# An attention and feed-forward chain on one core: GpSimd multiplies q by its inverse norms, VectorE norms k alone; x turned is copied with contiguous writes; other orders of the streams' steps

## The chip, the cores and the metric

The kernel runs on one core of one Trainium2 chip. The time is the device time of one execution in microseconds. For the kernel before it is 1014.93 us, the median of three runs (1014.56 to 1015.24). All times read from the trace come from one further execution that was profiled.

## The reference, cut to what matters

Input: x of 16 batches, 256 tokens, 128 channels, float32, and the weights. For each batch, an attention block is followed by two layers, each of local attention and a gated feed-forward:

```python
# attention block: 8 heads of 64 for q, one head of 64 for k and v
xn = layer_norm(layer_norm(x)) * norm_g;  q = l2norm(16 * heads(xn @ Wq)) * 4;  k = l2norm(xn @ Wk) * 4
x1 = x + layer_norm(layer_norm(softmax(q @ k.T) @ (xn @ Wv) @ Wout) * out_norm_g)
h = layer_norm(x1)
# each of 2 layers: 8 heads of 64, windows of 64 tokens that look one window back
q, k, v = split(shift_token(h) @ wqkv)                  # 512 columns each
q, k = l2norm(q) * q_scale, l2norm(k) * k_scale         # t / |t|, for each token and head
q, k = q * cos * s + rotate_half(q) * sin * s,  k * cos / s + rotate_half(k) * sin / s
h = h + local_attention(8 * q, k, v) @ wo               # softmax over masked scores
n = layer_norm(shift_token(h)) * ln_g + ln_b;  a, g = split(n @ w1 + b1)
h = h + (a * gelu(g)) @ w2 + b2
# after both layers
out = x1 + layer_norm(h)
```

shift_token moves the second half of the channels one token later. The rotary turn and the norm commute up to the norm's factor, so the kernel turns q and k first and multiplies by the inverse norms afterwards.

## The kernel before, in words

One batch is the unit. Four batches are in work at once, as four streams (s = 0 to 3), and four rounds (k) follow one another. Each stream has its own tiles in SBUF and two PSUM banks of 512 columns (BK). A batch's 256 tokens are two tiles (t) of 128 tokens on the partitions.

Every engine has a generator per stream that issues one step of that stream's work up to each `yield`. The order in which an engine goes through the streams is written out by hand: the string for the engine in `TURNS` has one digit per step, and the digit is the stream whose next step is issued (`run_streams`). A stream's own steps keep their order; the string only interleaves the streams. An engine runs its instructions in the order of issue, and the semaphores (`Signal`) between the engines hold a step back until its inputs are there. So a step that waits holds up every later step of that engine, whichever stream it belongs to.

The steps of one layer's attention, for one stream, with the lines of the profile:

- TensorE turns h (L858), ScalarE copies it to xT (L476), the shifted half of the channels one column later. TensorE projects q, k and v for both tiles (L962) from xT.
- For each tile and for q and k (part 0 and 1), ScalarE squares the projection (L485), VectorE multiplies it by the cosine and the sine tables (`rotary_products`, L713 and L716), GpSimd adds the two products into ta (L381), VectorE sums the squares by head (`squared_norms`, L721, L728), and GpSimd raises the 16 sums of q and k to the power -0.5 in one instruction (L385), which gives the inverse norms rn.
- VectorE multiplies q and then k in place in ta by rn (`normed_qk`, L735), 128 x 512 elements each. TensorE transposes q and then k (`turned_qk`, L858), ScalarE copies both (L497), and TensorE computes the scores over a mask (L983, L995).
- VectorE takes the negated maxima (L742), ScalarE the exponentials with their sums (L508), VectorE the reciprocals (L747), GpSimd the product of the probabilities with them (L392); then transposes (L1038), copies (L523, L528), the products with v (L1054, L1064) and the out projection (L879).

The feed-forward has a layer norm (VectorE, with a square root on GpSimd, L353), a transpose, the hidden products (L1094) with Gelu on ScalarE (L541), a product on VectorE (L812) and the second product (L1107). The attention block at the head of each round works on 9 inverse norms at a time (L368), uses no maxima, and has its exponentials at L452 and its sums and values at L891. Exponentials and Gelu lie in different function tables of ScalarE; changing from one to the other shows as an ACT_TABLE_LOAD in the trace.

At the start, SyncE issues the loads in one queue: x of stream 0, ident, norm_g, Wkv, Wq, then x of streams 1 to 3 and the rest. VectorE's first step of stream 0 scales the projection weights (L557, L558), then come the statistics of x (L600 to L620), a square root on GpSimd (L359) and the normed x (L613) that TensorE turns first.

Of the kernel before, what the change touches and what calls it, by code (L numbers as in the profile page):

```python
# [70 lines left out]
def sandwich_kernel(nc: bass.Bass, x, norm_g, Wq, Wkv, Wout, out_norm_g, wqkv, q_scale, k_scale, wo,  # L71
# [4 lines left out]
    with ExitStack() as ctx:  # L76
# [128 lines left out]
        qk_n = Signal("qk_normed", 3 + 2 * TILES * DEPTH)  # L205
# [44 lines left out]
        def half(e):  # L250
            return slice(64 * e, 64 * e + 64)
# [84 lines left out]
        def _(pool):  # L336
# [12 lines left out]
            def parts(s, k):  # L349
# [24 lines left out]
                def layer_attention(l):  # L374
                    for t in range(TILES):
                        j = l * TILES + t
                        for part in range(2):
                            yield
                            pool.wait_ge(qk_t[s], qk_t.at(k, part_at(l, t, part)))
                            this = slice(part * INNER, (part + 1) * INNER)  # L380
                            pool.tensor_tensor(t1[s][:, t, this], t1[s][:, t, this], t2[s][:, t, this],  # L381
                                               ALU.add).then_inc(qk_rot[s], 1)
                        yield
                        pool.wait_ge(ss_ready[s], ss_ready.at(k, TILES + j))
                        pool.tensor_tensor(rn[s][:, t, :], sm[s][:, t, :], halfpow[:, 0:2 * HEADS],  # L385
                                           ALU.pow).then_inc(rn_ready[s], 1)
                    for t in range(TILES):
# [23 lines left out]
        def _(act):  # L411
# [3 lines left out]
            def parts(s, k):  # L415
# [49 lines left out]
                def layer_attention(l):  # L465
# [85 lines left out]
        def _(dve):  # L551
# [37 lines left out]
            def parts(s, k):  # L589
# [39 lines left out]
                def attention_block():  # L629

                    if k == 0 and s == 0:
                        yield
                        scale_first_projections()
                    if k == 0:
                        yield
                        opening_stats(0)
                        yield
                        opening_normed(0)

# [64 lines left out]
                def layer_attention(l):  # L704
# [132 lines left out]
        def _(pe):  # L837
# [14 lines left out]
            def parts(s, k):  # L852
# [107 lines left out]
                def layer_attention(l):  # L960
# [157 lines left out]
def nothing():  # L1118
# [6 lines left out]
        "121002331020331002113223103220123100123301230121302302132013"  # L1125
    ),
    "gpsimd": (
        "0123001122330000000110101012112100212221233231103333322122030300332003111111202022001212113333303121"
        "2022330330021231132232330000000110010120120112222212131311032323232333130303200010111320210200112221"
        "1130302231321203030313232311323220303300101010110010122100221222110132322333232313033033200100311011"  # L1130
        "1002022112112332302232321303133032201011332223030300000110110110102120121231123202233331332223203030"
        "320001111131002020222211232310133323210333321323"
    ),
    "scalar": (
        "0001021121020023001313001230101112302010102201011223130210133020330032020030220001012120013013103310"
        "0311200212100311202110111131322132213102132122302330320331332222022102022313203333130303332132200110"
        "2333110020012210011001211100020301001201111322332111133122212332233022222331323021322100321330303303"
        "0333103101000001201011311003232230212023210330132212222211320110032101303232002320302100003123010001"
        "3133000103022120130221013211121122111111221322113032120322322232030332233323023313303303311313020321"
        "2112030101000120021312100330021001210013020012013112113211312112212033023203223223220122020100121333"  # L1140
        "3033103333033103033201302212110121021211200310210320323013221112332120312003332233203303012010012101"
        "2031000110130030003201311120213002213011112211221112210223033222323220322303232233132301331013033333"
        "0031331031220102102010003311030210021001001132010012201111321232132132312122223133222202320223231330"
        "2330113333033100333201232110100200001110021221003101023300132131231321123210122002002303333220002132"
        "3100100221031013000001103313311113231212011002110211111221333223322023230212303022223322332022132013"
        "0133330330331301021223001201000100211032210003002203030122122011322221133221111131221310212330203310"
        "323332223312113333331333232223333"
    ),
    "vector": (
        "0001213200301012112233320301100000102000020010000131001000012112103121110211201103212223112123113203"  # L1150
        "1221032003330223332332212300103132233330221000033023132101020030322311101032121101100012202120103121"
        "1120222321130113332030233332223230112213321230330113010330100330020010212231132131131030323223222323"
        "2223032301330130000200120100001011000200031211301020112112101222222213122321111311321023100222233330"
        "2321323333002333013331333202001310210120020111100231310021113100002222031010022232231111312100113202"
        "0323322332133000233211221000130100130103333011233223123121231211233322002222232131033030333030213301"
        "2300101001000011131002111110002031200201201111122222323211202011230232322223332320312333332001133033"
        "3311033102303010202010131103201110023211100002030120311011132223211220221213333232032222333220032121"
        "1133003333013012330210321201020010120112121133332002232223232013013303330303131000020012001001010100"
        "1102012311010101322112111013322122131212030223202333312312233312223302200330223333101030323012030100"
        "2100112122010113000023113010202210232233222213121212102223131313021302333330202303131333100133301232"  # L1160
        "121120332231132233223333"
    ),
    "tensor": (
        "0021012102003013101320103202101012101020100332130120103020320311002002111200312022311313001121232002"
        "3201331010220131302332121103013101233123032010110320230202202322132130011313302323323011020313312221"
        "2122001101202320110300201233031013320213131131312323012300221122312013230000230031233113021301033032"
        "0101203112010330123223223323203010321022023121210332001012013211002300201231301201302231301100021223"
        "0221013223233112120011013113302123023112032032331232000023323102023131030133121122131102013301302022"
        "1212132100330120230200230331013210030123121113013110023232013230232120002100211112102331032130303233"
        "0312323230112212210203210101323220130120333300312120312003120113323230303101001201211211032201031032"  # L1170
        "0220310022130132002301132212110113033221233003221332322301002011233013001121330213303131332031202102"
        "0123122310302101220032031013302013200211323212331013132223112031202231202101332320002031303311123031"
        "2211030023012012301223010220103301033012233103012331210213010202011003323232001011232102103101223010"
        "3103132031231210332201100110122131332213231030310223302310002021222302301232003213113301031321202102"
        "0123322310021012321331002200302233022323030113122021313113021030123303110012202331211322313233131123"
# [53 lines left out]
```

## Time and profile before

| | |
|---|---|
| median of 3 runs | 1014.93 us (1014.56 to 1015.24) |
| profiled execution | 1015.93 us, of which the span of the trace is 1014.1 us |
| TensorE matmuls | 943.4 us busy, 93% of the span |
| TensorE weight loads (beside matmuls) | 662.7 us |
| VectorE | 772.4 us, 76% |
| ScalarE | 766.8 us, 76% |
| GpSimd | 617.2 us, 61% |

The span runs from the first to the last instruction. Busy time counts an instruction from its start to its end; the ends of matmuls are modelled, so TensorE's busy time says that it had work, not that it ran at its peak. PE is TensorE, PEld its weight loads, DVE VectorE, ACT ScalarE, POOL GpSimd, SP SyncE. The names in a row are the program's tiles, output first, without the stream's number; ps is PSUM.

### The profile page before, as it was taken

The numbers are of one execution on the slowest core, as the hardware profiler recorded it, in microseconds if no ns is written. First come the engines' busy times: TensorE is split into PE (matmuls) and PEld (weight loads), VectorE is DVE, ScalarE is ACT, GpSimd is POOL, SyncE is SP. The second block draws the span as 40 slices with busy tenths as digits, with TensorE's granted clock in tenths as the row PEclk, the third lists the DMA queues.
The fourth block names the chain that finished last, engine by engine and source line by source line (L and its number), as shares of the span: only waits on it lengthen the run. The fifth ranks groups of instructions, "written<-read, shape, count | busy, mean of one in ns | idle before, by whom it ended". The sixth has DMA issues, their size and how long they took to land.

```text
span 1014.1 us, 24677 instructions
## 1 busy us (share of the span) xinstructions
PE 943.4 (93%) x9496; PEld 662.7 (65%) x9496; DVE 772.4 (76%) x2268; ACT 766.8 (76%) x2163; POOL 617.2 (61%) x479
## 2 busy tenths in 40 slices
PE   5999899999999999989899989999899999899996
PEld 3655677567766566757676557666676657576675
DVE  5387877987676887978764878796885788869876
ACT  4657687888666689799776578989886677698993
POOL 5237766885334676776631577587843465948861
PEclk9999999999999999999999999999999999999999
DMA  6001000000000000000000010000000001000000
GB/s 197 2 2 38 17 12 2 22 12 8 11 17 22 12 23 12 1 23 2 22 17 2 1 42 18 12 12 12 23 12 7 1 2 27 22 2 12 22 12 21
DMA packets 16374, 18.63 MB, mean 18 GB/s; under 512 B 4437, under 2 KB 11393, under 8 KB 16257
## 3 DMA queue, kind: packets, MB, share of 16 engines
q1 hardware_dynamic: 16257, 17.06, 6.4%
q8 instruction: 75, 1.23, 0.5%
q14 instruction: 42, 0.34, 0.1%
HBM read 6.56 MB, written 2.10 MB: 9 GB/s over the span
## 4 chain that ended last, share of the span: by engine, by line
PE 57%; ACT 26%; DVE 13%; issue 2%; POOL 0%; DMA 0%; SPq 0%; POOLq 0%; ACTq 0%; DVEq 0%
ACT ta L508 10%; PE ps L962 9%; PE ps L891 7%; PE ps L879 6%; PE ps L858 6%; PE ps L940 5%; PE ps L1094 5%; PE ps L1038 3%; PE ps L995 3%; PE ps L1107 3%; ACT ta L452 2%; DVE ta L713 2%; PE ps L1054 2%; DVE tb L716 2%; PE ps L1064 2%
## 5 line engine op out<-in xcount | busy, mean ns | idle before, releaser
L381 POOL TENSOR_TENSOR ta<-ta,tb 128x512 f32<-128x512 f32 x128 | 165.1, 1299 | 99.2 <-DVE tb L716 99.0
L962 PE MATMUL ps<-wqkv_s,xT 128*128 128x512 f32 x384 | 199.1, 615 | 9.5 <-DVE tb L716 5.5
L508 ACT ACTIVATE ta<-ps,nmax 128x128 f32<-128x128 f32 x512 | 182.8, 387 | 22.7 <-DVE nmax L742 21.8
L385 POOL TENSOR_TENSOR rn<-sm,halfpow 128x16 f32<-128x16 f32 x64 | 189.4, 2961 | 8.3 <-DVE sm L728 7.4
L392 POOL TENSOR_TENSOR ta<-ta,rsm 128x512 f32<-128x512 f32 x128 | 140.0, 1102 | 59.9 <-DVE rsm L747 59.7
L353 POOL TENSOR_TENSOR rstd<-arg,halfpow 128x2 f32<-128x2 f32 x80 | 58.0, 725 | 180.4 <-DVE arg L609 119.5
L508 ACT ACTIVATION_READ_ACCUMULATOR ta<-ps,nmax 128x1 f32 x512 | 115.9, 226 | 0.0
L742 DVE TENSOR_REDUCE nmax<-ps 128x4 f32<-128x512 f32 x128 | 84.6, 683 | 30.8 <-PE ps L995 30.2
L713 DVE TENSOR_TENSOR ta<-ps,tab 128x512 f32<-128x512 f32 x128 | 87.2, 682 | 25.5 <-ACT tc L485 25.0
L858 PE MATMUL ps<-ident,ta 128*128 128x128 f32 x672 | 98.9, 278 | 6.0 <-DVE ta L735 5.1
L858 PEld LDWEIGHTS ps<-ident,ta 128*128 128x128 f32 x672 | 76.7, 142 | 38.1 <-issue 16.6
L1094 PE MATMUL ps<-xT,w_s 128*128 128x256 f32 (+1 forms) x384 | 98.2, 386 | 1.7 <-ACT xT L535 1.4
L485 ACT ACTIVATE tc<-ps 128x512 f32<-128x512 f32 x128 | 76.7, 610 | 23.3 <-PE ps L962 16.0
L735 DVE TENSOR_TENSOR ta<-ta,rn 128x512 f32<-128x512 f32 x128 | 93.5, 757 | 0.0
L452 ACT ACTIVATE ta<-ps 128x512 f32<-128x512 f32 x128 | 71.6, 601 | 28.9 <-PE ps L940 28.5
L962 PEld LDWEIGHTS ps<-wqkv_s,xT 128*128 128x128 f32 x384 | 61.6, 191 | 43.6 <-issue 18.8
L716 DVE TENSOR_TENSOR tb<-ps,tab 128x512 f32<-128x512 f32 x128 | 87.0, 680 | 0.0
L1038 PE MATMUL ps<-ident,ta 128*128 128x128 f32 x512 | 78.3, 280 | 9.1 <-ACT ta L508 7.6
L721 DVE TENSOR_REDUCE ss<-tc 128x8 f32<-128x512 f32 x128 | 83.0, 672 | 0.0
L368 POOL TENSOR_TENSOR rn<-sm,halfpow 128x9 f32<-128x9 f32 x32 | 57.6, 1806 | 38.1 <-DVE sm L646 37.9
L523 ACT ACTIVATE tc<-ps 128x512 f32<-128x512 f32 x128 | 75.4, 619 | 7.0 <-PE ps L1038 6.8
L1038 PEld LDWEIGHTS ps<-ident,ta 128*128 128x128 f32 x512 | 56.9, 141 | 34.0 <-ACT ta L508 20.4
(118 smaller groups left out, 1977.4 us busy)
## 6 DMA issues: line engine op xcount, KB each, us to landing
tb<-tb SPq DMA_DIRECT2D x64, 128.0 KB, 2.3
xin<-in_L_attn_x_dram SPq DMA_DIRECT2D x16, 128.0 KB, 2.2
out_dram<-x SPq DMA_DIRECT2D x16, 128.0 KB, 1.8
wqkv_s<-in_L_ffn_wqkv_dram SPq DMA_DIRECT2D x2, 768.0 KB, 7.6
w_raw<-in_L_ffn_w_dram SPq DMA_DIRECT2D x1, 682.0 KB
wo_s<-in_L_ffn_wo_dram SPq DMA_DIRECT2D x1, 512.0 KB, 10.0
wq_s<-in_L_attn_Wq_dram SPq DMA_DIRECT2D x1, 256.0 KB, 3.1
wout_s<-in_L_attn_Wout_dram SPq DMA_DIRECT2D x4, 64.0 KB
```

The lines of the kernel that those rows point to most:

```text
L381: pool.tensor_tensor(t1[s][:, t, this], t1[s][:, t, this], t2[s][:, t, this], ALU.add).then_inc(qk_rot[s], 1)
L385: pool.tensor_tensor(rn[s][:, t, :], sm[s][:, t, :], halfpow[:, 0:2 * HEADS], ALU.pow).then_inc(rn_ready[s], 1)
L392: pool.tensor_tensor(probs, probs, rsm[s][:, t, e, :].unsqueeze(2).broadcast_to([P, PAIRS, P]), ALU.mult).then_inc(pn_ready[s], 1)
L452: act.activation(pa[s][:, c % 2, e, :, :].rearrange("p b n -> p (b n)"), BK[:, e, :], ACT.Exp, scale=SIM_SCALE).then_inc(p_sb[s], 1)
L508: ins = act.activation(pb[s][:, t, e, c, :], BK[:, e, cols(c)], ACT.Exp, bias=nmax[s][:, t, e, c:c + 1], accum_out=psm[s][:, t, e, c:c + 1])
L713: dve.tensor_tensor(t1[s][:, t, this].rearrange("p (h d) -> p h d", d=DH), heads, cs, ALU.mult)
L716: dve.tensor_tensor(t2[s][:, t, this].rearrange("p (h b d) -> p h b d", b=2, d=DH // 2), turned, sn, ALU.mult).then_inc(qk_t[s], 1)
L735: dve.tensor_tensor(by_head(qk[s][:, t, this]), by_head(t1[s][:, t, this]), rn[s][:, t, part * HEADS:(part + 1) * HEADS].unsqueeze(2).broa ...
L858: ins = pe.transpose(dst[:, cols(c)], src[:, cols(c)], ident[:, :])
L962: return pe.matmul(BK[:, bank, :], shifted(t), wqkv_s[l][:, part * INNER:(part + 1) * INNER], start=True, stop=True)
L1038: ins = pe.transpose(BK[:, bank, cols(c)], pb[s][:, t, e, c, :], ident[:, :])
L1094: ins = pe.matmul(BK[0:n, c % 2, part * TOK:(part + 1) * TOK], w1_s[l][:, part * HID + c0:part * HID + c0 + n], xT[s][:, 1:TOK + 1], start ...
```

## The change

- The product of q with its inverse norms leaves VectorE. GpSimd does it in a step of its own right after the power of the same tile, in place in ta, with the same operands. It waits there for its own power through the same semaphore (`rn_ready`), and signals a new semaphore, `q_n`. VectorE's `normed_qk` becomes `normed_k` and does k only. TensorE waits for `q_n` ahead of q's transposes and for `qk_n` ahead of k's.
- The copy of turned x into xT goes through the same elements in another order: before, it read PSUM contiguously and wrote xT with a step of two elements; now it writes xT contiguously and reads PSUM with a step of 128 elements.
- On VectorE, the opening statistics and the normed x of stream 0 come ahead of the scaling of the projection weights.
- All five order strings are new. GpSimd's has 64 digits more (512), VectorE's 64 fewer (1060); those of TensorE (1216), ScalarE (1233) and SyncE (60) keep their length.

```diff
@@ -202,7 +202,8 @@
         kv_sb = Signal("v_in_sbuf", 1 + TILES * DEPTH)
         ss_ready = Signal("norms_squared_ready", TILES * (1 + DEPTH))
         rn_ready = Signal("inverse_norms_ready", TILES * (1 + DEPTH))
-        qk_n = Signal("qk_normed", 3 + 2 * TILES * DEPTH)
+        qk_n = Signal("first_qk_or_k_normed", 3 + TILES * DEPTH)
+        q_n = Signal("q_normed_by_gpsimd", TILES * DEPTH)
         qkT_ps = Signal("qkT_in_psum", 3 + 2 * TILES * DEPTH)
         qkT_sb = Signal("qkT_in_sbuf", 3 + 2 * TILES * DEPTH)
         s_ps = Signal("scores_in_psum", HEADS + 2 * TILES * DEPTH)
@@ -384,6 +385,11 @@
                         pool.wait_ge(ss_ready[s], ss_ready.at(k, TILES + j))
                         pool.tensor_tensor(rn[s][:, t, :], sm[s][:, t, :], halfpow[:, 0:2 * HEADS],
                                            ALU.pow).then_inc(rn_ready[s], 1)
+                        yield
+                        pool.wait_ge(rn_ready[s], rn_ready.at(k, TILES + j))
+                        q = by_head(qk[s][:, t, 0:INNER])
+                        pool.tensor_tensor(q, q, rn[s][:, t, 0:HEADS].unsqueeze(2).broadcast_to([P, HEADS, DH]),
+                                           ALU.mult).then_inc(q_n[s], 1)
                     for t in range(TILES):
                         for e in range(2):
                             yield
@@ -473,8 +479,8 @@
                     yield
                     act.wait_ge(xT_ps[s], xT_ps.at(k, 1 + 3 * l))
                     for e in range(2):
-                        ins = act.activation(xT[s][half(e), e:e + TOK].rearrange("p (n t) -> p t n", t=TILES),
-                                             BK[half(e), 1, 0:TOK].rearrange("p (t n) -> p t n", t=TILES), copy)
+                        ins = act.activation(xT[s][half(e), e:e + TOK].rearrange("p (n t) -> p n t", t=TILES),
+                                             BK[half(e), 1, 0:TOK].rearrange("p (t n) -> p n t", t=TILES), copy)
                     ins.then_inc(xT_sb[s], 1)
                     for t in range(TILES):
                         for part in range(2):
@@ -628,14 +634,14 @@
 
                 def attention_block():
 
+                    if k == 0:
+                        yield
+                        opening_stats(0)
+                        yield
+                        opening_normed(0)
                     if k == 0 and s == 0:
                         yield
                         scale_first_projections()
-                    if k == 0:
-                        yield
-                        opening_stats(0)
-                        yield
-                        opening_normed(0)
 
                     for t in range(TILES):
                         yield
@@ -727,14 +733,13 @@
                         link(sums)
                         dve.tensor_reduce(sm[s][:, t, :], ss[s][:, t, :, :], AX_X, ALU.max).then_inc(ss_ready[s], 1)
 
-                    def normed_qk(t, part):
-                        this = slice(part * INNER, (part + 1) * INNER)
-                        dve.wait_ge(qk_rot[s], qk_rot.at(k, part_at(l, t, part)))
-                        if part == 0:
-                            dve.wait_ge(rn_ready[s], rn_ready.at(k, TILES + l * TILES + t))
+                    def normed_k(t):
+                        this = slice(INNER, 2 * INNER)
+                        dve.wait_ge(qk_rot[s], qk_rot.at(k, part_at(l, t, 1)))
+                        dve.wait_ge(rn_ready[s], rn_ready.at(k, TILES + l * TILES + t))
                         dve.tensor_tensor(
                             by_head(qk[s][:, t, this]), by_head(t1[s][:, t, this]),
-                            rn[s][:, t, part * HEADS:(part + 1) * HEADS].unsqueeze(2).broadcast_to([P, HEADS, DH]),
+                            rn[s][:, t, HEADS:2 * HEADS].unsqueeze(2).broadcast_to([P, HEADS, DH]),
                             ALU.mult).then_inc(qk_n[s], 1)
 
                     def negated_max(t, e):
@@ -756,18 +761,16 @@
                         for part in range(2):
                             yield
                             squared_norms(t, part)
-                    for part in range(2):
-                        yield
-                        normed_qk(0, part)
+                    yield
+                    normed_k(0)
                     for e in range(2):
                         yield
                         negated_max(0, e)
                     for e in range(2):
                         yield
                         inverse_sums(0, e)
-                    for part in range(2):
-                        yield
-                        normed_qk(1, part)
+                    yield
+                    normed_k(1)
                     for e in range(2):
                         yield
                         negated_max(1, e)
@@ -965,7 +968,10 @@
                     def turned_qk(t):
                         for part in range(2):
                             yield
-                            pe.wait_ge(qk_n[s], qk_n.at(k, turned_at(l, t, part)))
+                            if part:
+                                pe.wait_ge(qk_n[s], qk_n.at(k, 3 + l * TILES + t))
+                            else:
+                                pe.wait_ge(q_n[s], q_n.at(k, l * TILES + t))
                             if t == 0:
                                 pe.wait_ge(kv_sb[s], kv_sb.at(k, 1 + l * TILES + part))
                             else:
@@ the order strings at the end of the file (TURNS): all five are replaced; the heads of three of them @@
     "gpsimd": (
-        "0123001122330000000110101012112100212221233231103333322122030300332003111111202022001212113333303121"
...
+        "0123001212330000000011000110111212101021222213232113033333221323232030332000000311111112010220021221"
...
     "scalar": (
-        "0001021121020023001313001230101112302010102201011223130210133020330032020030220001012120013013103310"
...
+        "0001021123200130001200133101102110202101032201011221233010330021330022003002200010213210130133311000"
...
     "vector": (
-        "0001213200301012112233320301100000102000020010000131001000012112103121110211201103212223112123113203"
...
+        "0002131230001021112232330031100000021000021000001100103002112113121100211201130212221312231123123200"
...
```

## Rows read from the trace of the kernel before

**Rows 1.** The page: busy us, share of span, instructions; GpSimd in 40 slices

```profile
PE 943.4 (93%) x9496; PEld 662.7 (65%) x9496; DVE 772.4 (76%) x2268; ACT 766.8 (76%) x2163; POOL 617.2 (61%) x479
...
POOL 5237766885334676776631577587843465948861
```

**Rows 2.** Stretches: start:end, length, busy us of each engine (instructions), TensorE clock, DMA

```profile
0.00:13.40 13.40, 2.57 (x8) 1.69 (x9) 5.59 (x32) 2.29 (x5) 6.07 (x35) 1.00 0.48 132
...
995.00:1014.10 19.10, 11.59 (x78) 9.24 (x74) 11.22 (x47) 3.82 (x8) 2.79 (x4) 0.93 0.08 27
sum 1014.10, PE 943.39 PEld 662.67 DVE 772.43 ACT 766.82 POOL 617.16; mean PE 94.34 PEld 66.27 DVE 77.24 ACT 76.68 POOL 61.72
```

**Rows 3.** Waits of TensorE's matmuls: for whom, us in total, times, longest

```profile
PE ps L1038 <- ACT ta L508: 7.6, 14, 1.8
PE ps L962 <- DVE tb L716: 5.5, 8, 1.5
PE ps L858 <- DVE ta L735: 5.1, 10, 1.0
...
PE ps L1078 <- DVE h L780: 0.8, 2, 0.5
```

**Rows 4.** The page: chain that ended last, shares of the span

```profile
PE 57%; ACT 26%; DVE 13%; issue 2%; POOL 0%; DMA 0%; SPq 0%; POOLq 0%; ACTq 0%; DVEq 0%
```

**Rows 5.** Pieces of the chain: start us, us, what

```profile
81.23 0.08 DVE ta L735
81.82 0.68 DVE ta L735
...
151.63 1.28 ACT L541
...
847.43 0.69 DVE ta L735
...
990.14 1.28 ACT L541
```

**Rows 6.** The page, groups: busy us, mean ns of one, idle before

```profile
L381 POOL TENSOR_TENSOR ta<-ta,tb 128x512 f32<-128x512 f32 x128 | 165.1, 1299 | 99.2 <-DVE tb L716 99.0
...
L392 POOL TENSOR_TENSOR ta<-ta,rsm 128x512 f32<-128x512 f32 x128 | 140.0, 1102 | 59.9 <-DVE rsm L747 59.7
...
L735 DVE TENSOR_TENSOR ta<-ta,rn 128x512 f32<-128x512 f32 x128 | 93.5, 757 | 0.0
```

**Rows 7.** Timeline of the opening: start us, us, instruction, idle before it

```profile
5.80 0.29 DVE L557 TENSOR_SCALAR wkv_s<-wkv_s,ng 128x128 f32<-128x128 f32 x1 [5.80 <-DMA wq_s<-in_L_attn_Wq_dram]
...
6.40 0.48 DVE L600 BATCH_NORM_STATS2 zst<-xin 128x6 f32<-128x128 f32 x2
...
7.19 0.17 DVE L620 TENSOR_SCALAR zarg<-zmv 128x2 f32<-128x2 f32 x1
...
7.51 0.70 POOL L359 TENSOR_TENSOR zrstd<-zarg,halfpow 128x2 f32<-128x2 f32 x1 [3.81 <-DVE zarg L620]
...
11.49 1.22 PE L913 MATMUL ps<-wkv_s,xT 128*128 128x128 f32 x4 [1.82 <-ACT xT L421]
```

**Rows 8.** Timeline of VectorE and GpSimd about 389 and 424 us

```profile
388.85 1.27 POOL L381 TENSOR_TENSOR ta<-ta,tb 128x512 f32<-128x512 f32 x1
...
389.07 2.19 DVE L735 TENSOR_TENSOR ta<-ta,rn 128x512 f32<-128x512 f32 x2
...
422.91 2.91 POOL L385 TENSOR_TENSOR rn<-sm,halfpow 128x16 f32<-128x16 f32 x1
...
424.11 1.28 DVE L735 TENSOR_TENSOR ta<-ta,rn 128x512 f32<-128x512 f32 x2
```

**Rows 9.** Single lines of ScalarE: durations ns min/median/max, first and last start

```profile
L476 ACT ACTIVATE xT<-ps x64: 378/400/431, 57.9 to 951.1; 64x256 f32<-64x256 f32 x64
...
L528 ACT ACTIVATE qT<-ps x64: 580/598/692, 104.4 to 995.3; 128x512 f32<-128x512 f32 x64
...
L497 ACT ACTIVATE qT<-ps x64: 578/598/667, 72.7 to 980.0; 128x512 f32<-128x512 f32 x64
```

**Rows 10.** Loads of x in the first 12 us: from issue to landing

```profile
DMA to landing us min/median/max: 2.1/3.0/3.2
```

**Rows 11.** Table loads of ScalarE at Gelu and exponentials: durations ns, first and last start

```profile
L541 ACT ACT_TABLE_LOAD  x32: 1283/1283/1283, 137.1 to 990.1; - x32
...
L508 ACT ACT_TABLE_LOAD  x26: 1283/1283/1283, 142.5 to 984.6; - x26
```

More of the change, by code:

```diff
@@ L638, in attention_block @@
                         opening_normed(0)
+                    if k == 0 and s == 0:
+                        yield
+                        scale_first_projections()
                     for t in range(TILES):
@@ L1138 @@
[L1138 to L1142, printed above, removed]
@@ new lines @@
+        "0112321123100120211001012121321313213112032122303023320332122302302212202331230333130333233021002101"
+        "3231301020002110211001102101002300201120113112321311311223132232320322332212332021322300112333030033"
+        "0333031000011001201011311002233230212021203303213221222211012103021330013003222230302100003132100000"
+        "0131003102013322311220301212111122111111221322113230120323222232033230232333233013330303313101203131"
+        "2013201201000102031020123130001002011123020101230112113211311021222133002233222203312233012022010213"
@@ new lines @@
+        "3303133330033023131013032202110121022131100210023322103011232112323120301203333322330010021201032110"
+        "2030011001133000003231221011300012132011111221221110221223033222232230322330232233312301130313033333"
+        "0013331302120112002001003013013100211020011032001102021311113123222132322211332231322220220232213332"
+        "0330113333033130301023113201200200101021010210013020132031301322112331132201220012003230333220030212"
+        "0100310221310013001010331033011132130212100110121211112132123322330222030322330122223223320223103301"
@@ L1153 @@
[L1153 to L1157, printed above, removed]
@@ new lines @@
+        "1010333320323323223112321130132233010033001130300000211211323213113210032332232223222230323303130103"
+        "0002002010100011100000231112100321201201121222213212321112311302132102202333323232331032033030331133"
+        "2320300012110100001112123123100123011002200311032210221313222110110002323233223330302210311102330120"
+        "3101000103321103322231311211212322303320222222133310303300330321330132001010100001111100231201100312"
+        "0022101221101232221320112012302323222333203232132303301313303310313100323012020101011302312100213200"
@@ L1162 @@
+        "1010103031120113232221212232113303232322233032200121021130331330011323022230310100120011120121321223"
+        "3002232223303213031303330303310000120001201010010101102113210013122111203011322212132112030322023331"
+        "3221332323230122203030233310013032031201320011011021212000132003131002210202322233212132211002223113"
+        "313123203323300330211333101033132322111233223100123233223333"
     ),
     "tensor": (
-        "0021012102003013101320103202101012101020100332130120103020320311002002111200312022311313001121232002"
@@ L1175 @@
-        "0123322310021012321331002200302233022323030113122021313113021030123303110012202331211322313233131123"
+        "0001231201003201301101202301021012101020100332130120032010321100002021312120131022303113112120320322"
+        "1003312012001023123033121130103113012332032010010210230220232322102130311323130323323101020313312222"
+        "1021201101023321021002033010302203311213113132131320312302012131223201230002020330331311030210330310"
+        "2101203112010310323322223323201032301220023121201302013020132100110230201321313200022130101031201223"
@@ new lines @@
+        "1221030232031312122011013123130123023113202323032320100203323120201331033102111201231130013321302021"
+        "2021312023310122003302012330130120032031121101301320123321301203210322001012021321210131302103320332"
+        "1303231321201223201203210310213220130103332130032120321001230133123032310010102101322131202011031030"
+        "2223031100220130020312312212011131033222301320233132322300012013120313021103132013313032130231132002"
+        "0112202313031012320320200113302013002312131223231320132132311201202302120231231032002013130332113101"
@@ L1176 @@
+        "2302310023012201322101020201303301032130233130012312310201021020311030233203201011232110203103212131"
+        "0031302132321310030220011210121321332112313003203233012311202002022030231322102033113130211032203101"
+        "2033222103120103213210320200302233022312300301321232113113102301230303110012322031211321232333123113"
         "2332322232333333"
```

39 lines of the change are left out of this document (9 added, 30 removed).

## The prediction

> **What bounds the kernel now.** I read the page's busy times first [rows 1]: TensorE's matmuls fill 943.4 of 1014.1 us, VectorE and ScalarE some 76% each, GpSimd 61%. Then the stretches [rows 2]: at a granted clock of 1.00 TensorE works 2.57 us of the first 13.40; it works 11.59 of the last 19.10; between them 943.39 - 2.57 - 11.59 = 929.2 us of 981.6. So 10.8 us are idle at the start, 7.5 at the end, 52 in the middle, and only idle time can be won. TensorE's waits [rows 3] say whom the middle waits for: first the exponentials (7.6), then the sine products (5.5) and the product with the inverse norms, L735 (5.1). Eight rows name VectorE as the releaser, the one wait of the start left out; they run from 5.5 down to 0.8 and come to 19.1 us. Last the chain of waits [rows 4]: TensorE 57%, ScalarE 26%, VectorE 13%, GpSimd 0%. GpSimd has room, and L735 does hold the chain in places: 17 pieces between 81 and 848 us, 15.5 us together, some 21 of its 128 instructions; the first and last stand in [rows 5].
>
> **Part 1, q's product moves to GpSimd.** VectorE loses 64 of the 128 instructions of L735 at 757 ns: 48.5 us of its 772. GpSimd gains 64 of a shape that it runs already at L392, a product with a broadcast vector, at 1102 ns; the sum L381, with two full inputs, takes 1299 [rows 6]. 64 x 1.1 = 70 us takes GpSimd to 687 us, 68%. Only the slices that stand at 8 or 9 tenths now [rows 1] have under 5 us of 25 left; there it can run late.
>
> The delay for one tile, beside an idle TensorE: now q is there 0.68 us after the inverse norms (an L735 of the chain [rows 5]; one with nothing beside it has 0.64) and k twice that. After, GpSimd must wait for its own power (from a release to GpSimd's next start it is 7.51 - 7.36 = 0.15 us at the opening [rows 7]) and q is there after 0.15 + 1.1 = 1.25, 0.57 us later; k is there after 0.68. TensorE turns q before k, so half a microsecond is lost first, not won. Behind GpSimd's new wait stand its own later steps; counted through the new string, 31 of the 64 products follow their power directly, and before the other 33 stand 28 products with inverse sums, 19 sums, 9 square roots, 6 powers and 6 other q products. So each q product that comes to stand on the chain loses about 0.5 us; at today's share (21 of 128) some 10 of 64 do: +5 us. Against it the chain loses the q half of L735's 15.5 us, -7.75, and VectorE, lighter by 48.5 us, reaches the products, maxima and norms behind it 0.7 us sooner per tile. I value that at a quarter of the 19.1 us, -4.8 (ends: none of it, and half, -9.5). Together -7.5; the ends are -17 (no delay on the chain) and the third rival's +16.
>
> **Collisions.** L735 has both inputs in SBUF, and so has GpSimd's work. Two of L735 took 2.19 us from 389.07, while L381 ran from 388.85 for 1.27; two took 1.28 from 424.11, when GpSimd was in a power [rows 8]. So L735 and a large product or sum of GpSimd don't run at once. The 64 that stay pay 757 - 640 = 117 ns each at today's rate, 7.5 us; at worst each meets the q product of its own tile, which the same power releases, and pays 1.04, 66 us. I take 0.2 us each, 13 us of VectorE's time, near today's end because VectorE is never found idle before L735 (0.0 in [rows 6]): it comes when the order brings it, not when the power ends. A sixth of that on the chain: +2.
> The Trainium skill (SBUF — State Buffer, Who interferes with whom) says that a VectorE instruction with two SBUF inputs contends with a GpSimd one that reads SBUF, and that whichever is issued second is fully blocked until the first has finished. The trace agrees: 2.19 us against 1.28. By that rule the split into two engines wins no time where both start on one signal, which is the third rival.
>
> **Part 2, the copy of turned x.** 64 copies at L476 write with a step of two elements and take 0.400 us for 256 columns [rows 9]; now they write without a step. L497 needs 0.598 for 512 columns without any step, so 256 cannot be under 0.30: at most 6.4 us of ScalarE go. L528, which reads PSUM with a step of two, has 0.598 as well, so that step is free, and the nearest rows say 0, which I take. The new read has a step of 128 elements, which no row shows: doubled copies would be 26 us more of ScalarE. ScalarE is on the chain with 26% of 1014, 264 of its 767 us, a third: ends -2 and +9.
> The Trainium skill (same page, Door 1: The DMA port swizzle, the note on cachelines) gives PSUM lines of 8 bytes and a penalty for every access that goes to a new line. By it the new read would pay at each element, up to the +9 (the fourth rival). L528, whose step of two 4-byte elements goes to a new line each time too, shows none.
>
> **Part 3, the orders.** The opening: VectorE waits 5.80 us for the projection weights, scales them, and takes stream 0's statistics only at 6.40 [rows 7]. In the new code the statistics go first. x lands 2.1 to 3.2 us after its issue at 0.7 [rows 10], so they start near 4.0, 2.4 us sooner; the transposes wait for the weights too, which are there by 5.80, and the scaling has the table load of ScalarE beside it (1.283 us). TensorE's first projection, at 11.49 now, comes near 9.1: -2.4, and as TensorE has little idle time from 13.4 us on, that goes through to the end.
> ScalarE's string goes more often between exponentials and Gelu: counted through the strings, 64 changes of function before, 68 after (at the layers the trace has 32 + 26 loads [rows 11], 6 elsewhere). A load is 1.283 us, and of the 58 some 24 are pieces of the chain, first and last in [rows 5]: 4 x 24/58 x 1.283 = +2.1. The other moves are small: 477 of TensorE's 1216 steps keep their place in the string, the mean move is 1.1 places, the largest 10. SP's moves I cost at nothing: TensorE has no wait for a moved v. No row prices the rest; it can take up or give back part of the 52 us. I take -1.5, ends -8 and +8.
>
> **The sum** against the profiled execution's own 1015.93 us (span 1014.1 and 1.8 around it): -7.5 + 2 + 0 - 2.4 + 2.1 - 1.5 = -7.3, 1008.6; that execution lay 1.0 above the median of the runs shown, so 1007.6.
>
> **Rivals.**
> First, the lighter VectorE is worth nothing, since the delay of q eats it: the opening and the loads remain, -2.4 + 2.1 = -0.3, 1014.6. For it: a tile's latency gets no shorter, and GpSimd's 0% of the chain can only rise. Against: the 19.1 us. Chance 0.17; this is the case within 0.2% (2 us, about what a measurement of this kernel can tell).
> Second, a larger gain: q's half leaves the chain with nothing in its place (-7.75), half of the 19.1 goes (-9.5), opening and loads -0.3: 1014.9 - 17.6 = 997.4. For it: GpSimd is idle for 397 us. Against: its slices at 8 and 9. Chance 0.13.
> Third, slower: q's product on GpSimd and k's on VectorE start on one signal and meet, tile after tile. Then k pays 1.04 us, VectorE is held for 0.64 + 1.04 = 1.68 us where the two products cost 1.51, and nothing is relieved: 64 x 1.04 x 21/128 = +10.9 on the chain, the delay of q +5, opening and loads -0.3, 1014.9 + 15.6 = 1030.5; with half of the tiles, 1025. It decides once the k products pay over 0.757 us each, a mean of L735 over 1.4 us. For it: the one release. Against: 33 of the 64 q products don't stand next to their power, and VectorE comes late to L735. Chance 0.19.
> Fourth, the copies double in time: the forecast and +9, 1016.6 and more. For it: the unseen step; against: L528. Chance 0.05.
>
> **Chances and range.** The forecast, 1000 to 1012.9, has 0.46. Faster: 0.46 + 0.13 and 0.01 of the first rival, 0.60; same 0.16; slower 0.19 + 0.05 = 0.24. The range 998 to 1021 takes in the ends of the orders and of the copy and goes half-way to the third rival; some 0.07 is left out below and 0.10 above.
>
> **What would show it.** VectorE busy near 735 us, GpSimd near 690; L735 64 times at under 0.9 us (over 1.4: the third rival); 68 table loads; the copy at 0.40 us; the first projection near 9.1 us; TensorE's idle time in the middle near 47 us. The forecast is wrong if TensorE's waits for GpSimd come to over 8 us, if the copy takes over 0.5 us, or if the idle time in the middle grows although VectorE is lighter.

## The result, and the profile after

The changed kernel takes 991.76 us (median of 4 runs, 990.77 to 993.06) against 1015.09 for the one before: a ratio of 0.977, 95% interval 0.9757 to 0.9782, some 23.3 us. The forecast was faster, at 1007.6 with a range from 998; the gain is three times the one forecast, and outside the range.

The page of the kernel after: busy times, and GpSimd in 40 slices.

```profile
PE 934.1 (94%) x9496; PEld 661.6 (67%) x9496; DVE 739.4 (75%) x2204; ACT 765.8 (77%) x2167; POOL 680.3 (69%) x543
...
POOL 5248876996345777978632787788953477969971
```

VectorE is 33 us lighter than in [rows 1] and GpSimd 63 heavier, near what was worked out; GpSimd stands at 9 tenths in several slices, and in its chain share it now shows:

```profile
PE 57%; ACT 23%; DVE 14%; POOL 3%; issue 3%; POOLq 0%; DVEq 0%; ACTq 0%
```

The stretches at both ends, in the columns of [rows 2].

```profile
0.00:13.40 13.40, 5.24 (x11) 2.65 (x12) 7.21 (x36) 2.88 (x6) 5.89 (x35) 1.00 0.44 127
...
970.00:989.00 19.00, 11.70 (x74) 9.16 (x68) 11.73 (x50) 3.81 (x8) 2.79 (x4) 0.93 0.08 28
```

The first stretch has 2.7 us more of matmuls than in [rows 2]. Between the two TensorE works 934.1 - 5.24 - 11.70 = 917.2 of 956.6 us: 39 us idle, where 52 were. The span is 25.1 us shorter; idle time gives 70.7 - 54.9 = 15.8 of it, TensorE's busy time the other 9.3, with the same 9496 matmuls. Some 1.7 us of that is the granted clock, as an estimate: it stands at 0.83 in two stretches of 10 us before (120 to 130 and 880 to 890) and in one after (610 to 620). The rest I take to be waiting inside the modelled ends of matmuls; the weight loads' waits fell as well, that for the norm product from 16.6 to 8.4 us.

TensorE's matmuls and whom they waited for, in the columns of [rows 3].

```profile
PE ps L1044 <- ACT ta L514: 5.6, 6, 1.4
PE ps L989 <- ACT kT L503: 5.6, 11, 1.2
PE ps L861 <- DVE y L619: 2.7, 3, 1.2
...
PE ps L965 <- DVE tb L722: 2.1, 5, 0.8
...
PE ps L861 <- DVE ta L740: 1.1, 2, 0.9
...
PE ps L861 <- POOL ta L391: 0.5, 1, 0.5
```

The wait for the norm product fell from 5.1 to 1.1 + 0.5 us, that for the sine products (L722, L716 before) from 5.5 to 2.1. The groups of the product itself, and of the work in its neighbourhood on GpSimd:

```profile
L386 POOL TENSOR_TENSOR rn<-sm,halfpow 128x16 f32<-128x16 f32 x64 | 187.9, 2935 | 4.1 <-DVE sm L734 3.2
...
L391 POOL TENSOR_TENSOR ta<-ta,rn 128x512 f32<-128x512 f32 x64 | 67.5, 1057 | 2.4
...
L740 DVE TENSOR_TENSOR ta<-ta,rn 128x512 f32<-128x512 f32 x64 | 54.7, 861 | 0.8 <-POOL rn L386 0.8
...
L547 ACT ACT_TABLE_LOAD x34 | 43.6, 1283 | 0.6
...
L514 ACT ACT_TABLE_LOAD x27 | 34.6, 1283 | 0.5
```

q's product takes 1.057 us on GpSimd, and k's 861 ns where the two had 757 on average. There are 34 + 27 table loads at the layers where [rows 11] had 32 + 26.

### The profile page after: what moved, and what is told of

It is laid out like the page before. It is cut to its first block, busy times and chain, and to the rows that moved or that the text cites. A ratio compares the mean times of both kernels' runs of the same rounds, so it can differ in the third digit from the quotient of the medians.

```text
span 989.0 us, 24679 instructions
## 1 busy us (share of the span) xinstructions
PE 934.1 (94%) x9496; PEld 661.6 (67%) x9496; DVE 739.4 (75%) x2204; ACT 765.8 (77%) x2167; POOL 680.3 (69%) x543
## 4 chain that ended last, share of the span: by engine, by line
PE 57%; ACT 23%; DVE 14%; POOL 3%; issue 3%; POOLq 0%; DVEq 0%; ACTq 0%
ACT ta L514 9%; PE ps L965 8%; PE ps L894 7%; PE ps L861 6%; PE ps L882 6%; PE ps L943 6%; PE ps L1100 5%; PE ps L1044 3%; PE ps L1001 3%; PE ps L1113 3%; PE ps L1070 2%; ACT tc L491 2%; DVE ta L719 2%; ACT tc L529 2%; DVE tb L722 2%
## 5 line engine op out<-in xcount | busy, mean ns | idle before, releaser
L965 PE MATMUL ps<-wqkv_s,xT 128*128 128x512 f32 x384 | 196.5, 607 | 4.3 <-ACT xT L482 2.1
L722 DVE TENSOR_TENSOR tb<-ps,tab 128x512 f32<-128x512 f32 x128 | 86.9, 679 | 0.0
L529 ACT ACTIVATE tc<-ps 128x512 f32<-128x512 f32 x128 | 75.4, 615 | 11.4 <-PE ps L1044 11.2
L1100 PEld LDWEIGHTS ps<-xT,w_s 128*128 128x128 f32 (+1 forms) x384 | 63.5, 179 | 21.2 <-issue 6.4
```

The lines of the kernel that those rows point to most:

```text
L529: act.activation(pT[s][:, e, :, :], BK[:, bank, :].rearrange("p (c n) -> p c n", c=PAIRS), copy).then_inc(av_act[s], 1)
L722: dve.tensor_tensor(t2[s][:, t, this].rearrange("p (h b d) -> p h b d", b=2, d=DH // 2), turned, sn, ALU.mult).then_inc(qk_t[s], 1)
L965: return pe.matmul(BK[:, bank, :], shifted(t), wqkv_s[l][:, part * INNER:(part + 1) * INNER], start=True, stop=True)
L1100: ins = pe.matmul(BK[0:n, c % 2, part * TOK:(part + 1) * TOK], w1_s[l][:, part * HID + c0:part * HID + c0 + n], xT[s][:, 1:TOK + 1], start ...
```

## The experiments

All times are medians, each beside runs of the kernel before on the same chip (1014.7 to 1015.7); differences are against those, or against 991.76 for kernels made from the changed one. One engine's new string with the others' old ones was not tried, so no run says which engine's string carries what. The edits are shortened to what changes.

**1. The parts one by one.** The move alone: the code of the change, GpSimd's old string with a step added behind each power, VectorE's old string without the q steps.

```diff
# e_assign: kernel before, with q_n, GpSimd's product and normed_k as in the change
 gpsimd string:  ... add q, add k, power, +q product+ ...
 vector string:  ... -q product-, k product ...
```

> The kernel before with one part of the change alone: GpSimd multiplies q by its inverse norms, directly behind its power in GpSimd's order, and VectorE's order loses the q steps; all other orders, the copy and the opening stay as before. Theory 1 (the lighter VectorE is the gain): 1003 us or less, more than half of the 23.3 us, with VectorE near 737 us busy. Theory 2 (the new orders are the gain, and the move only makes room for them): within 4 us of 1015 or slower, since the q product reaches TensorE half a microsecond later and nothing else moves.

Measured: 1033.51, ratio 1.0184 (1.0169 to 1.0200), +18.4 us. Theory 1 falls. The chain of this kernel, from the page:

```profile
PE 48%; ACT 21%; DVE 16%; POOL 12%; issue 3%; DMA 0%; SPq 0%; POOLq 0%; DVEq 0%; ACTq 0%
```

GpSimd holds 12% where it held nothing [rows 4]. k's product is no slower than in the changed kernel, 856 ns against 861, so the meeting of the two products is not what sets the two kernels apart. It still has a price. The second line is b_noq (below), which has the same orders but no q product: VectorE is busy there for 730.7 us, here for 747.0. What those 16.3 us cost in the old orders was not separated.

```profile
L740 DVE TENSOR_TENSOR ta<-ta,rn 128x512 f32<-128x512 f32 x64 | 54.5, 856 | 1.6 <-POOL rn L386 1.5
...
L734 DVE TENSOR_TENSOR ta<-ta,rn 128x512 f32<-128x512 f32 x64 | 46.4, 730 | 0.0
```

TensorE waits little for q itself, 3.6 us. What grew more are the waits for the normed h and y, which stand behind GpSimd's square roots: 9.9 us here (the first two lines; the third is q), 3.1 before (the last two).

```profile
PE ps L861 <- DVE h L619: 5.8, 8, 1.8
...
PE ps L861 <- DVE y L619: 4.1, 5, 2.6
...
PE ps L861 <- POOL ta L391: 3.6, 2, 2.3
...
PE ps L858 <- DVE h L613: 1.7, 3, 0.9
...
PE ps L858 <- DVE y L613: 1.4, 2, 1.1
```

A part of the loss is TensorE's clock. In the columns of [rows 2], two stretches of e_assign, then the second of them in the kernel before:

```profile
116.00:121.00 5.00, 2.16 (x16) 1.50 (x14) 4.82 (x19) 3.37 (x18) 0.90 (x3) 0.99 0.00 0
121.00:131.00 10.00, 9.77 (x35) 7.59 (x36) 4.48 (x25) 3.06 (x7) 8.42 (x6) 0.50 0.16 40
...
121.00:131.00 10.00, 10.00 (x96) 7.15 (x95) 8.25 (x34) 4.83 (x9) 8.99 (x7) 0.83 0.16 40
```

TensorE worked only 2.16 of 5 us, then had a granted clock of 0.50, the lower level of 1.2 GHz, for 10 us, in which it did 35 matmuls where the kernel before did 96 (not all of the same kinds). I took stretches of 10 us, up to the last 20 to 30 us, and summed the part of each by which its granted clock lies below 1.00. As an estimate, that is the time which the lower level took: 3.4 us before and 1.7 after, 8.5 in e_assign, and 17.0 in e_assign_late, 11.9 in e_orders and x_pooldummy, 5.1 in b_dummy and b_pooldummy, 0.0 in x_dummy (one profiled execution each). So some 5 of the 18.4 us here come this way. In the trace that is about the 5.5 us by which TensorE is busy for longer (948.9 against 943.4); its idle time is 11.4 us longer (82.1 against 70.7).

The other half, the changed kernel with q's product back on VectorE:

```diff
# e_orders: changed kernel, GpSimd's product out, on VectorE instead
+ normed_q(t): waits for rn_ready, then tensor_tensor(q, q, rn) .then_inc(q_n)
+ a step ahead of normed_k(0), and one between the maxima and the reciprocals of tile 0 for tile 1
```

> The changed kernel with q's product given back to VectorE, each just ahead of where the order lets TensorE need it; the new orders, copy and opening stay. Theory 1 (the lighter VectorE): 1010 us or more. Theory 2 (the orders): 1003 us or less. A caution stands for both: the places of the 64 q products in VectorE's order had to be chosen anew, so a time above 1015 speaks against theory 2 only weakly.

Measured: 1033.28, ratio 1.0175 (1.0161 to 1.0189). Theory 2 falls as far as this run goes; of its +41.5 us against the changed kernel some 10 are the lower clock, by the estimate above. TensorE waits longest for the q products, and VectorE for the power ahead of them (the last column is VectorE's own idle time); the places that I chose for them are part of that.

```profile
PE ps L868 <- DVE ta L734: 17.9, 17, 2.4
...
L734 DVE TENSOR_TENSOR ta<-ta,rn 128x512 f32<-128x512 f32 x64 | 54.2, 847 | 13.7 <-POOL rn L386 13.6
```

The copy and the opening, each alone on the kernel before:

```diff
# e_copy
-xT[..].rearrange("p (n t) -> p t n"), BK[..].rearrange("p (t n) -> p t n")
+xT[..].rearrange("p (n t) -> p n t"), BK[..].rearrange("p (t n) -> p n t")
# e_open
-scale_first_projections(); opening_stats(0); opening_normed(0)     # stream 0
+opening_stats(0); opening_normed(0); scale_first_projections()
# x_copyold: changed kernel with the e_copy edit undone
```

> The kernel before with the copy of turned x alone changed (contiguous writes, PSUM read with a step of 128). By the trace after, the copy takes 380 ns where it took 400: 64 x 0.02 = 1.3 us of ScalarE, a third of it on the chain: 1014.7, no difference that can be measured. Rival (the copy is a part of the 23 us, since it stands on the path between TensorE's turn and its projections): 1012 or less.

> The kernel before with the opening alone changed: stream 0's statistics and normed x ahead of the scaling of the weights, digits of the orders as before. The first projection should start near 8.8 us where it started at 11.49, and the time be 1012.4 (-2.7). Rival (the start is taken up in the first 50 us by other waits): 1014.5 or more.

> The changed kernel with the copy of turned x as before (xT written with a step of two, 400 ns where it is 380). By the same edit on the kernel before (-1.1): 992.9. Rival (the copy stands on the path in the new orders): 996 or more.

Measured: the copy 1013.93, ratio 0.9988 (0.9979 to 0.9997), -1.1; the opening 1012.39, 0.9973 (0.9962 to 0.9983), -2.7; the old copy in the changed kernel 991.68, no difference. The line of the copy in e_copy (min/median/max in ns):

```profile
L476 ACT ACTIVATE xT<-ps x64: 364/381/416, 57.8 to 949.9; 64x256 f32<-64x256 f32 x64
```

It is 19 ns less than in [rows 9]. So opening and copy are 3.8 us, taken in the old orders, and about 19.5 of the 23.3 lie in the move and the orders (20.6 if the copy counts for nothing, as in the changed kernel). Neither of the two gained anything alone, as far as e_assign and e_orders can tell.

**2. Loads taken out.** q's product left out, with the old orders and the new.

```diff
# b_noq: kernel before without the q product; x_noq: changed kernel without it
-  q's product (VectorE's step or GpSimd's, and its digits)
-  pe.wait_ge(q_n ...)
+  pe.wait_ge(rn_ready ...); pe.wait_ge(qk_rot ...)
```

> The kernel before with q's product left out (q stays unnormed) and all old orders; VectorE is lighter by 64 products and GpSimd has no more to do. Theory A: 1005 us or less, since the lighter VectorE is all that is wanted, and the +18 us of the move alone come from GpSimd's late q product. Theory B: within 4 us of 1015, the old orders can't use the free time.

> The changed kernel with q's product left out on GpSimd as well (q stays unnormed; TensorE waits for the power of the norms instead). GpSimd falls from 680 to some 613 us. If GpSimd's q product stands beside other work in the new orders (chain share of GpSimd 3%): 985 us or more. If it is a price that the new orders still pay, as with the old orders: 975 or less.

Measured: b_noq 1010.39, -4.4 us, though VectorE is 41.7 us lighter (730.7); x_noq 989.15, -2.6, though GpSimd is 66.1 lighter (614.2). In these two, with the orders as they are, freed time is worth 0.10 and 0.04 us per us. Both theories of the first run had the wrong price: what VectorE loses is hardly used by the old orders. And GpSimd's product costs 1033.51 - 1010.39 = 23 us in the old orders, 2.6 in the new.

**3. GpSimd's order.**

```diff
# e_assign_late: e_assign, each q product 0 to 10 steps behind its power, nearly as many as in the new string
# x_qdirect: changed kernel, every q product directly behind its power
```

> The move alone with the old orders, as in the first such run, but with each q product put as many steps behind its power in GpSimd's order as the new order has it (0 to 9), so that 33 of the 64 let other streams' steps go first. Theory C (the +18 us are GpSimd's own order: sums and products of other streams held up behind q's product): 1024 or less. Theory D (the other engines' orders don't fit a q that comes from GpSimd): 1030 or more.

> The changed kernel with every q product directly behind its power in GpSimd's order (33 of 64 move forward by 1 to 9 steps). If it matters which step of GpSimd goes first, as it did with the old orders (+15 us for the reverse move): 1000 or more. If GpSimd has slack in the new orders: under 996.

Measured: 1048.64, another 15 us slower than e_assign, so theory D; and 993.27 for x_qdirect, +1.5 (the changed kernel's own runs spread over 2.3 us). GpSimd's string taken for itself explains neither the loss nor the gain. With the same load, a later q does cost in the old orders: TensorE waits 17.3 us for it in e_assign_late, 3.6 in e_assign. About half of the 15 us is the lower clock (17.0 - 8.5, the estimate above).

```profile
PE ps L861 <- POOL ta L391: 17.3, 8, 4.1
```

**4. Loads put in.** 64 instructions that nobody reads, on one engine at a time.

```diff
# x_dummy, b_dummy (VectorE, ahead of each k product); x_dummy_half: only for tile 1
+dve.tensor_reduce(junk[:, n, :], tab[l], AX_X, ALU.add)
# x_actdummy (ScalarE, ahead of each copy of turned k)
+act.activation(junk, tab[l], copy)
# x_pooldummy (GpSimd, behind each q product), b_pooldummy (behind each power)
+pool.tensor_tensor(junk, tab[l], ones.broadcast, ALU.mult)
```

> The changed kernel with VectorE given back the time that the q products took and nothing else: ahead of each of the 64 k products it reduces a constant table of 512 columns (about 0.67 us, one SBUF input, nobody reads the result). VectorE goes from 739 to some 782 us busy, no data depends on it. Theory A (VectorE's time is what limits the new orders: the lighter VectorE is the gain): 1010 us or more. Theory B (the orders fit better whichever engine multiplies q, VectorE has slack): under 998.

> The kernel before with 64 idle reductions (0.67 us each, nobody reads them) on VectorE, one ahead of each k product: the same load as in the run of that kind on the changed kernel, on the old orders. Theory A (VectorE's time is a limit in either order, and a fixed order loses from more load far more than it wins from less): 1030 us or more. Theory E (VectorE is tight only in the new orders): under 1024.

> The changed kernel with 64 idle copies of 512 columns (0.6 us each, nobody reads them) on ScalarE, one ahead of each copy of turned k. Theory A in its narrow form (VectorE alone is tight, since the chain has 14% of it): under 1000 us. Its wide form (any engine with 40 us more in a written-out order makes TensorE wait): 1008 or more, as VectorE's 40 us did.

> The changed kernel with 32 of the idle reductions on VectorE, those of the second tile only. If each costs the same, half of the 22.8 us: 1003. If there is slack up to a threshold: under 997.

> The changed kernel with 64 idle products (about 1.04 us each, nobody reads them) on GpSimd, one behind each q product; no result depends on them. GpSimd goes from 680 to some 747 us. If GpSimd has room and VectorE has none (0.5 us of time per us on VectorE): under 1005 us. If GpSimd's load costs what the other engines' did, half a microsecond per microsecond: 1020 or more.

> The kernel before with the same 64 idle products on GpSimd, one behind each power, and q still on VectorE: the load of the moved product without its dependence. The moved product alone costs 23 us more than the same kernel without q's product. If that is GpSimd's load (other streams' steps held up): 1030 or more. If it is the later arrival of q at TensorE: under 1022.

| idle load | busy us put in | time | change | per us |
|---|---|---|---|---|
| x_dummy, VectorE | 42.8 | 1014.55 | +22.8 | 0.53 |
| x_dummy_half, VectorE | 21.1 | 1006.10 | +14.3 | 0.68 |
| x_actdummy, ScalarE | 41.4 | 1010.65 | +18.9 | 0.46 |
| x_pooldummy, GpSimd | 71.3 | 1033.89 | +42.1 | 0.59 |
| b_dummy, VectorE | 43.2 | 1040.70 | +25.1 | 0.58 |
| b_pooldummy, GpSimd | 66.8 | 1042.63 | +27.4 | 0.41 |

Every engine beside TensorE pays about half a microsecond of time per microsecond of load, in the old orders and the new (ScalarE was tried in the new alone), GpSimd with the most idle time as well. Theory E and theory A's narrow form fall. No slack shows: half of VectorE's load costs more than half.

The matmuls' waits in the changed kernel with the load on VectorE show where it goes:

```profile
PE ps L865 <- DVE ta L744: 15.0, 27, 1.3
```

and with it on ScalarE:

```profile
PE ps L998 <- ACT kT L512: 20.4, 38, 1.7
```

and with it on GpSimd:

```profile
PE ps L870 <- POOL ta L394: 10.2, 8, 2.8
PE ps L870 <- DVE y L628: 9.6, 8, 3.1
...
PE ps L1053 <- POOL ta L407: 5.1, 5, 1.8
```

The first has TensorE wait 15.0 us for k's product (L744, L740 in the changed kernel) where it waited 1.1; the second 20.4 for the turned k that the idle copies stand in front of, where it waited 5.6 us; the third for what stands behind the idle products on GpSimd: q's product, the normed y behind a square root, and the product with the inverse sums. I read it so, though no run tests it step by step: the steps are there just in time in the strings, and a load goes into TensorE's waits right behind the place where it is put.

b_pooldummy shows that load on GpSimd is enough for a loss of this size: with q still on VectorE it costs 27.4 us, where the moved product costs 23. It doesn't show that the move loses its time in the same places. VectorE, too, is busy for 25.6 us more (798.0 against 772.4), 15.9 of them in its own norm products, which take 881 ns instead of 757 [rows 6], and TensorE waits for these most, 14.0 us, where e_assign has 1.1:

```profile
PE ps L867 <- DVE ta L744: 14.0, 20, 1.7
...
L744 DVE TENSOR_TENSOR ta<-ta,rn 128x512 f32<-128x512 f32 x128 | 109.4, 881 | 2.8 <-POOL rn L388 2.8
```

How much of the 27.4 us is GpSimd's steps held up, and how much the VectorE that it slows, was not separated. The chain of b_pooldummy:

```profile
PE 39%; DVE 26%; POOL 17%; ACT 15%; issue 3%; DMA 0%; SPq 0%; POOLq 0%; DVEq 0%; ACTq 0%
```

**5. The old loads on the new orders.** x_noq and x_dummy in one kernel.

```diff
# x_noq_dummy: x_noq, and the idle reductions of x_dummy
```

> The changed kernel's orders with the loads of the old assignment: q's product left out on GpSimd (q stays unnormed) and 64 idle reductions on VectorE in its place, one ahead of each k product. If the two edits add up (-2.6 and +22.8): 1012, no better than the old orders at the same loads (the kernel before less its opening and copy, 1011.3), so that the new orders are worth something for the new loads alone. If the new orders are better orders whatever the loads: 1003 or less.

Measured: 1011.31, where 1012 was the sum and 1011.3 the old orders with opening and copy taken off. The four corners, opening and copy in brackets where the kernel lacks them:

| | old orders | new orders |
|---|---|---|
| old loads | 1015.1 (less 3.8: 1011.3) | 1011.3, with an idle stand-in |
| new loads | 1033.5 (less 3.8: 1029.7) | 991.8 |

In this form the new orders are no better for the old loads, and the new loads are worse in the old orders. The gain of 19.5 us belongs to the pair. The 1029.7 takes it that opening and copy add up with the move, which no run shows. The upper right corner hangs on where VectorE's load is put and what waits for it: e_orders, with q's real product at places of my choosing, has 1033.28 there. Neither came below the old orders.

## Why the prediction was wrong

The direction was right; the size was not, and the step that failed is the term for the orders: "No row prices the rest; it can take up or give back part of the 52 us. I take -1.5, ends -8 and +8." With the new loads the new strings are worth 1029.7 - 991.8 = 38 us, by the estimates above some 7 of them through the clock; with the old loads they gained nothing. I had taken the small mean move of 1.1 places, counted for TensorE alone, as a small effect. My reading, not shown step by step: where steps come just in time, one place is a whole instruction of another stream.

- What bounds the kernel: right that TensorE does, wrong that "only idle time can be won". 9.3 of the 25.1 us came out of TensorE's busy time.
- Part 1, "Together -7.5", ends -17 and +16: the move in itself was +18.4 with the old strings, outside its ends. The delay of q, put at +5, is the smaller part of that loss: TensorE waits 3.6 us for q in e_assign. The larger waits stand behind other steps of GpSimd, which the prediction counted but did not price; and load on GpSimd alone loses as much (b_pooldummy, +27.4). The gain from the lighter VectorE, put at -7.75 and -4.8, is -4.4 in the old orders (b_noq). "GpSimd has room" was read from 61% busy and 0% of the chain. It doesn't follow: x_pooldummy and b_pooldummy pay 0.59 and 0.41 us per us.
- Adding the terms up: the move and the orders were priced as a sum, each for itself. They are +18.4 alone and -38 after it; no sum of separately judged edits could show that.
- Collisions: 0.2 us for each k product over 0.64 gave 0.84; the mean is 0.861. The third rival's mark (over 1.4 us) was not reached, though its time of 1030.5 is near that of the move alone; there k's product took 0.856.
- Part 2, 0 with ends -2 and +9: -1.1 in the old orders, nothing measurable in the new. Read and write changed together and the copy takes 20 ns less, so a cost of the read, if there is one, is smaller than what the write gives back; the two were not separated. The Trainium skill (SBUF — State Buffer, Door 1: The DMA port swizzle) gives PSUM lines of 8 bytes and a penalty for accesses that go to a new line. No net penalty shows in ScalarE's copy of 256 columns: 380 ns, 400 before.
- The opening, -2.4: -2.7. The first projection starts at 8.82 instead of 11.49 [rows 7], in e_open as here, and all of it goes through to the end. The statistics start at 3.73, by the profile released by a preset of GpSimd (rsm) and not by x:

```profile
3.73 0.49 DVE L606 BATCH_NORM_STATS2 zst<-xin 128x6 f32<-128x128 f32 x2 [3.73 <-POOL rsm L347]
...
8.82 1.22 PE L916 MATMUL ps<-wkv_s,xT 128*128 128x128 f32 x4 [1.82 <-ACT xT L427]
```

- The table loads: 68 as counted. What the four cost was not measured; their +2.1 is inside the term of the orders.
- The rivals: the second, 997.4, came nearest in time, by a larger worth of the lighter VectorE; b_noq shows that this relief is worth 4.4 us in the old orders, so that it came near by luck. No rival had the orders as its mechanism.

What stays open: whether other orders, planned for the old loads, could have gained as much. The runs show that these don't (1011.3, 1033.3) and that the old ones hardly use freed time (b_noq). Nor is it shown which of the moved steps carry the 38 us.

## What to carry to other kernels

In a kernel whose engines run written-out orders of several streams, price load and order together. In this one, with the order left as it was, each microsecond put in cost about half a microsecond, and each one taken out gave back a tenth or less. A low busy share or a chain share of 0% doesn't say that an engine has room; 64 idle instructions on it do, in one run. When a change comes with re-laid orders, the range has to hold the whole of the idle time and the waiting inside the busy time, since the rows of the old order price neither. And where a run loses more than its waits explain, look at the granted clock of its stretches.

## What the runs showed that was not expected

Taking out and putting in are not alike: VectorE's product removed from the old orders gave 4.4 us for 41.7, an equal load put in cost 25.1 for 43.2. What differs is whether the order was laid out with the load in it: the idle reductions that x_noq_dummy has more than x_noq are worth 1011.31 - 989.15 = 22.2 us, put in or taken out. TensorE's busy time followed the waits, 934.1 us after, 943.4 before and 953.0 with b_dummy, for the same 9496 matmuls; the lower clock accounts for some 3.4 of these 18.9 us (1.7, 3.4 and 5.1 by the estimate above).
